# Mamba-and-experts hybrid on one core: fold of the experts' sums and order of work at an image's beginning

## The edit

Three edits. In the experts' loop VectorE folds four sums to two in one instruction, and a second matmul into the same bank adds the two while turning them. At an image's beginning the projections, copies, convolutions and the first silu of units 0 and 1 come ahead of softplus; the step projection uses another PSUM bank (pyy for px) for it; the second half's softplus is cut in two around the first half's splits. The running sums are split two cuts at a time, so that ScalarE and VectorE can work on different cuts, with one copy in place of two for the middle part.

```diff
@@ TensorE
-    weights, out = w_in[:, i, 616:648], px[i * 32:(i + 1) * 32, ...]
+    weights, out = w_in[:, i, 616:648], pyy[i * 32:(i + 1) * 32, ...]
...
+                pe.wait_ge(staged, HEAD + (b * (NG + 1) + 1) * NBR)
+                project_x(0, 0, (0, 1), x_mm)
+                project_x(0, 0, (2,), bc_mm)
                 for t in range(NT):
...
+                    if t == 1:
+                        pe.wait_ge(x_copied, HEAD + b * (CONVS + 1) + 1)
+                        project_x(1, 0, (0, 1), x_mm)
+                        pe.wait_ge(bc_copied, HEAD + b * CONVS + 1)
+                        project_x(1, 0, (2,), bc_mm)
...
-                    mm(o, quarter_sum[h][:, 0, :], ident[:], start=False, stop=True).then_inc(comb_mm, 1)
+                    mm(o, quarter_sum[h][:, 0, :], ident[:], start=False, stop=False)
+                    mm(o, quarter_sum[h][:, 1, :], ident[:], start=False, stop=True).then_inc(comb_mm, 1)
@@ ScalarE
-            def split_decays(cut, b):
...
+            def split_decays(cuts, b):
+                for cut in cuts:
+                    act.wait_ge(cum_mm, b * CUTS + cut + 1)
+                    af(cum[0:96, cut * CT:(cut + 1) * CT], (pyy, pd)[cut % 2][0:96, :], ACT.Copy).then_inc(cum_high, 1)
+                for cut in cuts:
+                    act.wait_ge(cum_rest, b * CUTS + cut + 1)
+                    af(cum[0:96, cut * CT:(cut + 1) * CT], cr[cut % 2], ACT.Copy).then_inc(cum_mid, 1)
+                for cut in cuts:
+                    act.wait_ge(cum_low, b * CUTS + cut + 1)
+                    af(cum[64:96, cut * CT:(cut + 1) * CT], cr[cut % 2][64:96, :], ACT.Copy).then_inc(cum_ready, 1)
...
                 copy_x(0, 0, ...); copy_bc(0, 0, ...)
+                for t in range(2): copy_steps(t)
+                copy_x(1, 1, ...); copy_bc(1, 1, ...)
+                copy_steps(2)
+                conv_tanh(0, b * CONVS, b * SILUS)
+                for t in range(3, NT // 2 + 1): copy_steps(t)
+                step_sizes(0, b)
+                copy_c(0, b * SILUS)
+                for t in range(NT // 2 + 1, NT): copy_steps(t)
+                step_sizes(1, b)
                 for half in range(2):
                     decay_factors(half, b)
+                    split_decays((2 * half, 2 * half + 1), b)
+                act.wait_ge(cum_ready, (b + 1) * CUTS)
                 ...                                     # skip_diag
-                conv_tanh(0, ...); copy_x(1, 1, ...); copy_bc(1, 1, ...); copy_c(0, ...)
@@ VectorE
-            def split_sums(cut, b):
...
+            def split_sums(cuts, b):
+                for cut in cuts:
+                    dve.wait_ge(cum_high, b * CUTS + cut + 1)
+                    if cut >= 2:
+                        dve.wait_ge(cum_ready, b * CUTS + cut - 1)
+                    v.scalar_tensor_tensor(cr[cut % 2], cum[0:96, cut * CT:(cut + 1) * CT], lower[0:96, 0:1],
+                                           (pyy, pd)[cut % 2][0:96, :], ALU.mult, ALU.add).then_inc(cum_rest, 1)
+                for cut in cuts:
+                    rest = cr[cut % 2][64:96, :]
+                    ...
+                    v.tensor_tensor(rest, rest, cum[64:96, cut * CT:(cut + 1) * CT], ALU.subtract).then_inc(cum_low, 1)
...
+                convolve(0, ...) for all taps
+                for i in range(NBR): v.memset(state[i][:], 0.0)
                 silu(0, b, b * SILUS, b * (NG * NBR * 2), b * (NG * NBR))
+                step_bias(0, b)
                 convolve(1, ...) for all taps
+                softplus(0, b, 0, len(LOG1P))
+                step_bias(1, b)
+                softplus(1, b, 0, len(LOG1P) // 2)
+                scale_factors(0, b)
+                split_sums((0, 1), b)
+                softplus(1, b, len(LOG1P) // 2, len(LOG1P))
+                scale_factors(1, b)
+                split_sums((2, 3), b)
...
                     v.tensor_tensor(quarter_sum[h], half_sum[h][:, 0:2, :], half_sum[h][:, 2:4, :],
-                                    ALU.add).then_inc(quarter_step, 1)
-                    dve.wait_ge(quarter_step, e + 1)
-                    v.tensor_tensor(quarter_sum[h][:, 0, :], quarter_sum[h][:, 0, :], quarter_sum[h][:, 1, :],
                                     ALU.add).then_inc(quarter_ready, 1)
```

More of the change, by code:

```diff
@@ L144, in hybrid_kernel @@
         cum = sb("cum", [P, L + UT], BF16)
+        lower = sb("lower", [P, 1])
         sums = sb("sums", [P, 8])
@@ L227, in hybrid_kernel @@
             ("power_copied", "powers_in", "factors_ready", "split_step", "factors_split", "branch_normed"))
-        factors_mm, quarter_step = sem("factors_mm"), sem("quarter_step")
+        factors_mm = sem("factors_mm")
         proj_in, experts_in = sem("proj_in"), sem("experts_in")
@@ L234, in hybrid_kernel @@
         skip_made = sem("skip_made")
+        past_cleared, lower_set = sem("past_cleared"), sem("lower_set")
         sums_dve, sums_step = sem("sums_dve"), sem("sums_step")
@@ L495, in project_steps @@
                 for i in range(NBR):
-                    weights, out = w_in[:, i, 616:648], px[i * 32:(i + 1) * 32, (t % 2) * TT:(t % 2 + 1) * TT]
+                    weights, out = w_in[:, i, 616:648], pyy[i * 32:(i + 1) * 32, (t % 2) * TT:(t % 2 + 1) * TT]
                     rows = slice(t * TROW, (t + 1) * TROW)
@@ L551, in _ @@
                         turn_steps(t - 1)
+                    if t == 1:
[3 more added lines that the diff above has]
+                        project_x(1, 0, (2,), bc_mm)
                 pe.wait_ge(steps_copied, (b + 1) * NT)
                 turn_steps(NT - 1)
-                pe.wait_ge(staged, HEAD + (b * (NG + 1) + 1) * NBR)
-                project_x(0, 0, (0, 1), x_mm)
-                project_x(0, 0, (2,), bc_mm)
                 for half in range(2):
@@ L609, in _ @@
                 spread_decays(0, 0)
[L610 to L613, removed]
                 turn_and_pair(0, 0, b * SILUS, b * AHEAD, b * (NG * NBR))
@@ L949, in _, with copy_steps @@
                 act.wait_ge(out_stored, HEAD + b * 16 * (L // (2 * P)))
-                for t in range(NT):
+                def copy_steps(t):
                     act.wait_ge(steps_mm, b * NT + t + 1)
@@ L953, in _ @@
                         act.wait_ge(dt_mm, b * NT + t - 1)
-                    af(xd[t % 2][:].rearrange("c q d -> c (q d)"), px[:, (t % 2) * TT:(t % 2 + 1) * TT], ACT.Copy).then_inc(steps_copied, 1)
-                for half in range(2):
-                    step_sizes(half, b)
+                    af(xd[t % 2][:].rearrange("c q d -> c (q d)"), pyy[:, (t % 2) * TT:(t % 2 + 1) * TT], ACT.Copy).then_inc(steps_copied, 1)
                 xl = act.snap(b * (CONVS + 1))
+                act.wait_ge(past_cleared, b + 1)
                 copy_x(0, 0, xl, b * CONVS, b * SILUS)
                 copy_bc(0, 0, b, b * CONVS, b * SILUS)
+                for t in range(2):
+                    copy_steps(t)
+                copy_x(1, 1, xl + 1, b * CONVS + 1, b * SILUS + 1)
+                copy_bc(1, 1, b, b * CONVS + 1, b * SILUS + 1)
+                copy_steps(2)
+                conv_tanh(0, b * CONVS, b * SILUS)
+                for t in range(3, NT // 2 + 1):
+                    copy_steps(t)
+                step_sizes(0, b)
+                copy_c(0, b * SILUS)
+                for t in range(NT // 2 + 1, NT):
+                    copy_steps(t)
+                step_sizes(1, b)
                 for half in range(2):
                     decay_factors(half, b)
-                    for cut in (2 * half, 2 * half + 1):
-                        split_decays(cut, b)
+                    split_decays((2 * half, 2 * half + 1), b)
+                act.wait_ge(cum_ready, (b + 1) * CUTS)
                 for i in range(NBR):
@@ L967, in _ @@
                 ins.then_inc(skip_made, 1)
[L968 to L971, removed]
                 def copy_tokens(j, n, m, q):
@@ L1128, in _ @@
             v.memset(branch_sums[:], 0.0)
+            v.memset(lower[:], -1.0).then_inc(lower_set, 1)
+            dve.wait_ge(lower_set, 1)
+            v.memset(lower[0:32, :], 0.0).then_inc(lower_set, 1)
+            dve.wait_ge(lower_set, 2)
             v.memset(cum[0:96, L:L + UT], 0.0)
@@ L1155, in step_bias, with softplus @@
                                 par("dtb").unsqueeze(1).broadcast_to([P, 2 * HG, NBR * NH]), ALU.add).then_inc(dtx_ready, 1)
-            def softplus(half, b):
+            def softplus(half, b, first, last):
                 steps = len(LOG1P)
@@ L1161, in softplus @@
                 q = b * 2 + half
-                dve.wait_ge(dt_exp, q + 1)
-                v.tensor_scalar(dtp[half], e, LOG1P[-1], None, ALU.mult).then_inc(poly_step, 1)
-                for r in range(1, steps):
+                if first == 0:
+                    dve.wait_ge(dt_exp, q + 1)
+                    v.tensor_scalar(dtp[half], e, LOG1P[-1], None, ALU.mult).then_inc(poly_step, 1)
+                for r in range(max(first, 1), last):
```

(13 more changed lines are left out.)

## The program it belongs to

```python
def _mamba(u, Wi, cw, Alog, dtb, Dp, nw, Wo):          # once per branch, 4096 tokens
    zxbcdt = u @ Wi
    z, xBC, dt = ...
    xBC = jax.nn.silu(lax.conv_general_dilated(xBC, cw[:, None, :], ...))   # 4 taps, depthwise
    dt = jax.nn.softplus(dt + dtb)
    dA = jnp.exp(dt * -jnp.exp(Alog))
    ...                                                # h = dA*h + dt*x B; y = h C
# at the end of an image: experts
    y = sum over e of gate[:, e] * (x @ expert_w[e] + expert_b[e])
```

## Baseline

| what | value |
|---|---|
| time, median of 3 runs | 9310.81 us |
| profiled execution, its own time | 9306.26 us |
| span of the profile | 9304.4 us |
| busy share PE / DVE / ACT / POOL | 82% / 87% / 55% / 16% |
| chain that ended last, share of DVE / issue / PE | 49% / 27% / 17% |
| expert loop of the first image, 1097.7 to 1201.0 us: DVE / PE busy | 92.29 / 87.16 us of 103.30, granted clock 0.99 |
| beginning of the second image, 1204 to 1290 us: DVE / PE / ACT busy | 39.93 / 47.33 / 36.92 us of 86.00, granted clock 0.76 |
| its step projection and turning on PE (L503, L511) | 1206.95 to 1230.55 us |
| its polynomial on VectorE (L1166), for each half | 7.23 us for ten instructions |
| one copy of a cut on ScalarE (L898, L901) | 1.02 and 1.05 us |

### Profiler output for the unedited kernel

One profiled execution on the slowest core, in us unless ns is written; L12 is line 12 of the kernel. 1 busy time (PEld: TensorE's weight loads), 2 busy tenths in 40 slices (PEclk: granted clock), 3 DMA queues, 4 the chain that ended last, 5 costly groups with the idle time before them and its releaser, 6 DMA issues.

```text
span 9304.4 us, 203706 instructions
## 1 busy us (share of the span) xinstructions
PE 7641.9 (82%) x58428; PEld 4734.3 (51%) x58428; DVE 8049.0 (87%) x14655; ACT 5104.6 (55%) x12218; POOL 1489.2 (16%) x2378
## 2 busy tenths in 40 slices
PE   5888778887788877888778887788877888778887
PEld 3655345553455534655345553455534655355553
DVE  6999679996799967999679996799967999679996
ACT  5666246652566525665256652566525665256652
POOL 1111111111111121111211112111121110211102
PEclk9999899998899989999899998899988999899998
DMA  1000000000000000000000000000000000000000
GB/s 36 2 2 9 22 15 2 2 9 23 14 2 2 9 24 14 2 2 9 24 14 2 2 9 25 13 2 2 10 25 12 2 2 12 23 12 2 2 13 23
DMA packets 153927, 101.29 MB, mean 11 GB/s; under 512 B 102529, under 2 KB 137097, under 8 KB 150793
## 3 DMA queue, kind: packets, MB, share of 16 engines
q1 hardware_dynamic: 153096, 93.07, 3.4%
HBM read 67.40 MB, written 25.62 MB: 10 GB/s over the span
## 4 chain that ended last, share of the span: by engine, by line
DVE 49%; issue 27%; PE 17%; DVEq 4%; ACT 2%; POOL 0%; ACTq 0%; SPq 0%; DMA 0%; POOLq 0%
DVE arena L1204 12%; DVE mix L1276 5%; DVE wide L1245 4%; DVE arena L1215 4%; DVE xd L1263 3%; DVE wide L1243 3%; DVE zg L1299 3%; PE px L745 3%; DVE state L1282 2%; PE pd L830 2%; DVE gm L1260 2%; DVE arena L1339 2%; PE px L503 1%; DVE mix L1516 1%; DVE mix L1166 1%
## 5 line engine op out<-in xcount | busy, mean ns | idle before, releaser
L1204 DVE SCALAR_TENSOR_TENSOR arena<-pre,conv_w,arena 128x256 f32<-128x256 f32 x4752 | 2160.9, 509 | 37.2 <-ACT arena L917 32.9
L439 POOL TENSOR_TENSOR arena<-state,dec 128x128 f32<-128x128 f32 x1024 | 508.8, 505 | 5762.1 <-DVE state L1282 5285.7
L982 ACT ACTIVATE ebuf<-pd 128x1024 f32<-128x1024 f32 x1032 | 1054.6, 1022 | 496.0 <-DVE mix L1276 496.0
L1276 DVE SCALAR_TENSOR_TENSOR mix<-ebuf,gm 128x1024 f32<-128x1024 f32 x1024 | 1247.6, 1218 | 0.0
L536 PE MATMUL px<-ust,w_in 128*128 128x256 f32 x3216 | 886.6, 387 | 0.0
L662 PE MATMUL pyy<-mix,xd 128*32 128x128 f32 x16384 | 660.7, 279 | 227.4 <-DVE mix L1276 227.3
L581 PE MATMUL pd<-shared,cum 128*128 128x512 bf16 x2064 | 621.0, 383 | 155.1 <-DMA shared<-cum_dram 155.1
L1263 DVE TENSOR_TENSOR xd<-pt,wd 128x512 f32<-128x512 f32 x1024 | 697.3, 681 | 0.0
L536 PEld LDWEIGHTS px<-ust,w_in 128*128 128x128 f32 x3216 | 620.8, 194 | 87.4 <-issue 0.4
L662 PEld LDWEIGHTS pyy<-mix,xd 128*32 128x32 f32 x16384 | 385.7, 109 | 520.4 <-DVE mix L1276 361.9
L977 ACT ACTIVATE btok<-pt 128x64 f32<-128x64 f32 x1032 | 219.5, 213 | 738.1 <-PE pt L593 738.0
(11 more groups left out here) (255 smaller groups left out, 15464.9 us busy)
## 6 DMA issues: line engine op xcount, KB each, us to landing
arena<-in_x SPq DMA_DIRECT2D x9, 2048.0 KB, 9.1
shared<-cum_dram SPq DMA_DIRECT2D x1032, 6.0 KB
zg<-in_x SPq DMA_DIRECT2D x64, 256.0 KB, 2.9
out<-br SPq DMA_DIRECT2D x128, 128.0 KB, 1.7
shared<-pairs_dram SPq DMA_DIRECT2D x8, 1024.0 KB, 5.2
power_dram<-power SPq DMA_DIRECT2D x512, 1.0 KB
cum_dram<-cum SPq DMA_DIRECT2D x24, 192.0 KB, 2.1
shared<-local_dram SPq DMA_DIRECT2D x8, 576.0 KB, 3.4
```

The costliest lines, as they stand in the source:

```text
L982: af(ebuf[:].rearrange("c h t -> c (h t)"), pd[:], ACT.Exp).then_inc(ebuf_ready, 1)
L1204: ins = v.scalar_tensor_tensor(o, pre[k % 2][:, t, r:r + UT], conv_w[:, i, t, r:r + 1], o, ALU.mult, ALU.add)
L1276: v.scalar_tensor_tensor(mix[j][:], ebuf[:], 1.0, gm[j][:].unsqueeze(1).broadcast_to([P, NH, P]), ALU.min, ALU.mult).then_inc(mix_ready, 1)
```

## On the chip

The edit saved 1.7% of the run time.

The changed kernel takes 9154.92 us (9154.38 to 9158.31, four runs) against 9315.02 us for the kernel before in the same comparison: a ratio of 0.983, interval 0.9813 to 0.9847, about 160 us faster.

The account below looks back on a forecast made before the run. VectorE was taken to pace the expert loop, TensorE after the change, and VectorE and ScalarE in turn an image's beginning. 9311 less 40 (experts) less 100 (beginnings, 12.5 per image) gave 9171 us, range 9110 to 9230.

Parts of the forecast that it names:

- VectorE sets the pace before, TensorE after: Expert loop: without VectorE's fold TensorE sets about 2.88 us a tile, 0.16 us less, some 40 us in all.
- the price of that second matmul: Expert loop, TensorE: the added second turning matmul lengthens a tile's work of 2.66 us by about 0.4 us.
- The overlap of one tile's end with the next tile's start: Expert loop, TensorE: back to back, expert matmuls' end overlaps the next tile's start, giving about 2.88 us a tile.
- The prediction's slower case: Second turning matmul costs 0.49 us, nothing overlapped, step copies delayed as much as splits save: about 9334 us; slower, chance 0.02.
- its 1.24 us as the fold's own time: Expert loop, VectorE: the fold to one sum takes 1.24 us for 128 columns, and TensorE waits for VectorE.
- The splits of the running sums in pairs: Image's beginning: four cuts' splits fall from 25.8 us to 14 in all, about 7 us for each pair.
- moving the convolutions ahead: Image's beginning: convolutions and silu behind the splits move into the wait for step projections.
- the last part 8 us earlier, not 12: Image's beginning: the last part comes 8 us earlier, not 12, as the second half's softplus stands behind the first pair.
- the 13.8 us behind the splits down to 8: Image's beginning, splits to scan: of 13.8 us, some 8 us stay for storing and reading back rows and first decay product.

## Afterwards

### Why the prediction was right, and which step of it failed

The prediction said 9171 us, about 140 us faster, 40 of it from the experts' loop and 100 from the images' beginnings, with 9110 to 9230 as the range. It measured 9154.92 us against 9315.02 for the kernel before, 160 faster. The direction, the range and the two stages were right; both shares were off, in opposite directions, and one step of the second was wrong.

**The main cause.** Two edits that act apart made the time. With VectorE's second fold moved to TensorE alone the kernel took 9230.69 us against 9306.44, 75.8 us faster; with the running sums split in pairs alone (two cuts in work at a time, and one copy by ScalarE fewer in each cut) it took 9209.21, 97.2 us faster. The third edit, the new order of convolutions, softplus and projections at an image's beginning, did not help: alone it made the kernel 20.7 us slower (9327.14 against 9306.44, ratio 1.0021, interval 1.0012 to 1.0031), of which 7.8 us lie in the images' beginnings and the first units of the scan. Without it the other two took 9138.58 us against 9303.72; by the whole time that is not told apart from the changed kernel (ratios 0.9822 and 0.983), but beginnings and first units took 703.5 us without the new order and 727.4 with it.

**Experts' loop: mechanism right, size off.** The step was that VectorE sets the pace before, TensorE after, so that most of the 1.24 us of the removed fold is not gained. That holds: a tile of 128 tokens went from about 3.04 to 2.78 us, TensorE is busy 77.90 of 78 us in the loop, and with the second turning matmul left out the tile took 2.55 us and the kernel 9100.58. The term that was mis-sized is the price of that second matmul: about 0.4 us was taken from the start-to-start times of the 128-column matmuls next to it, 0.41 and 0.32 us, and it cost 0.22. The overlap of one tile's end with the next tile's start, which the prediction set against it, was taken at about 0.18 us (2.66 + 0.4 - 2.88) and was 0.11 (2.66 - 2.55). So the tile was forecast at 2.88 us and took 2.78, and the stage gave 73.7 us in eight images instead of 40: 67 from 0.26 us a tile, the rest in the loop's first and last tiles. The prediction's slower case is a small slip: the second matmul at its whole 0.49 us comes to 2.66 + 0.49 - 3.04 = 0.11 us a tile by its own rows, not 0.09.

**What the fold was.** The prediction took its 1.24 us as the fold's own time. It was mostly waiting: a fold of 128 columns took three times what the one of 256 columns just ahead of it took (0.42 us), and it ended 0.16 us after GpSimd's addition of 1.29 us. With that addition cut to an eighth of its columns, the fold took 0.29 us and the kernel before 9186.29 us against 9303.72. So VectorE did set the pace, as the prediction said, but for about 0.95 us of each tile it did so because GpSimd held it. The Trainium skill, SBUF — State Buffer, section Who interferes with whom, says that a VectorE instruction with two SBUF inputs contends with a GpSimd instruction that reads SBUF (the memory on the chip in which both have their tiles), and that what they contend for is an exclusive lock; the trace agrees, with 1.24 us beside the whole addition and 0.29 us beside the short one. The addition to the residual, which has its second input in PSUM, took 0.28 us beside GpSimd's work in both kernels.

**Beginning of an image: one step failed.** The splits of the running sums in pairs were rightly forecast: 14 us for four cuts instead of 25.8, and 12.6 measured in the kernel with the pairs alone. The step that failed was that moving the convolutions ahead, with the second half's softplus cut around the first pair's splits, adds to this: "the last part 8 us earlier, not 12", and the 13.8 us behind the splits down to 8. Counted from the last tile of the image before, the end of the last split came at 71.1 us before, 57.6 with the pairs alone and 65.6 in the changed kernel: 5.5 us earlier, not 8. From there to the scan's first work it took 13.8, 13.8 and 8.5 us. So the new order hides 5.3 us of convolutions in the wait for the rows and pays 8.0 us on the path of the sums: its softplus of the second half ends later, for it waits 1.88 us for ScalarE's exponent and stands behind the first pair's splits, and TensorE's sums and ScalarE's copies keep VectorE waiting 1.88 us before the first pair and 3.86 and 2.24 us before the second. With the pairs in the old order VectorE waited 1.74 and 0.49 us between the pairs, and not before the first. The first unit of the scan loses another 0.9 us per image: in the second image VectorE waits there 0.51 and 0.61 us for ScalarE's copies and 1.10 us for its gate, where before it waited 0.39 us for a copy. In all the beginnings and first units are 82.4 us shorter in the changed kernel (forecast 100), and 106.3 us shorter with fold and pairs in the old order.

The two errors, 34 us too little for the experts and 18 too much for the beginnings, go opposite ways. That they left the time only 16 us off (9154.92 for 9171) is partly luck.

### What to carry to other kernels

When two engines hand each other pieces in turn, let them work on two pieces at a time before reordering anything: with one copy fewer in each cut this halved the 25.8 us, without touching what stands before or behind. Moving work into a wait pays only if it does not come ahead of, or push back, the work that ends that wait; count the last link's end in both orders. When an elementwise instruction takes longer than a wider one beside it, look at what GpSimd runs at that moment before taking its duration as work: here 0.95 of 1.24 us were GpSimd's. Shortening that addition brought the experts' stage to 666.3 us, further than the change did (724.6); that kernel leaves out seven eighths of the addition, so it shows what the hold was worth and is no design.

### What the runs showed that was not expected

The first of TensorE's running sums ran slower in the changed kernel, first before, then after:

```profile
1243.52 1.95 PE L529 MATMUL pyy<-upto,mix 128*32 128x128 f32 x48
```

```profile
1220.72 3.46 PE L531 MATMUL pyy<-upto,mix 128*32 128x128 f32 x48
```

The windows around them have these granted clocks (the third number from the end), again before and after:

```profile
1243.50:1248.00 4.50, 3.71 (x98) 3.42 (x96) 4.26 (x8) 1.89 (x3) 0.00 (x0) 0.99 0.01 4
```

```profile
1220.70:1226.00 5.30, 5.23 (x98) 4.63 (x96) 3.35 (x5) 1.90 (x4) 0.00 (x0) 0.70 0.01 3
```

A clock of 0.99 is the upper level of 2.4 GHz; 0.70 is a mix of it and the lower of 1.2 GHz. TensorE had idled ahead of both, 8.53 us before and 4.20 us after, so the length of the pause does not explain which one ran slow. The same 48 matmuls of the second half's first cut took 2.99 us before and 2.57 after, the other way round. This stays open.

Equal images take unequal times, and the difference lies behind the scan. In the kernel before, an image takes 969.1 to 976.3 us from the scan's first work to the first weighing. The scan from its second unit to its last piece of work on VectorE (L1260) takes 740 to 742 us of that in every image; the stretch from there to the first weighing, with norms and attention, takes 218.5 to 225.4. That stretch in the image where it was longest, and in one where it was shortest:

```profile
879.90:1105.30 225.40, 167.05 (x471) 76.37 (x470) 136.80 (x244) 77.43 (x123) 0.96 (x2) 0.83 0.08 27
2040.00:2258.60 218.60, 160.69 (x471) 73.52 (x470) 136.83 (x244) 77.59 (x124) 1.52 (x2) 0.86 0.08 28
```

Both have the same 471 matmul and 244 VectorE instructions, and VectorE is busy equally long; TensorE is busy 6.36 us longer in the slower one, at a granted clock of 0.83 against 0.86. What decides which clock an image gets is not shown. Differences of some 10 us between kernels are therefore better read from the stages that an edit touches than from the whole time.
